# Four-layer graph network: the third edge stage's third vector product on ScalarE, and the node stages' normalisation one turn later

## The chip, the cores and the metric

The kernel runs on one core of a Trainium2 chip. PE is TensorE, DVE is VectorE, ACT is ScalarE, POOL is GpSimd and SP is SyncE, which here issues transfers. The metric is the device time of one execution in microseconds (us); the kernel before has a median of 6918.79 us in 3 runs.

## The reference

Four message-passing layers run over a graph of 3125 nodes (160 features each: 64 scalars, then 32 vectors of 3) and 100000 edges, each followed by a residual and a layer norm without weights. The layer that the change touches most is the last one:

```python
s, v = x[:, :64], x[:, 64:].reshape(n, 32, 3)
ss, vv = s[src], v[src]
e0, e1 = sh[:, 0:1], sh[:, 1:4]
dot = einsum('eui,ei->eu', vv, e1)
out0 = C0 * (ss * e0 @ W1 + dot * INV3 @ W2)
p3 = (ss @ W3)[:, :, None] * e1[:, None, :] * INV3
p4 = einsum('eui,uw->ewi', vv * e0[:, :, None], W4) * INV3
p5 = einsum('eui,uw->ewi', cross(vv, e1[:, None, :]), W5) * INV6
m = concatenate([out0, (C1 * (p3 + p4 + p5)).reshape(-1, 96)], axis=1)
m_agg = segment_sum(m, dst, num_segments=n)
hs, hv = linear maps of the scalars and of the vectors of m_agg
x = layernorm(x + (x + relu(concatenate([hs, hv]))))
```

The dot product and the cross product of the far node's vector `vv` with the edge's vector `e1` need all nine products of their components.

## The kernel before

The edges lie sorted in memory. `edge_loop` is one edge stage; it runs three times: e1 (kind "conv", layer 2), e2 ("plain", layer 3) and e3 ("cross", layer 4). Each has 220 steps of 512 edges, 4 edges (`q`) in each of 128 partitions. In a step:

- SP loads the edges' records (`e_recs`). ACT turns the far nodes' numbers into whole numbers (`e_far`, L1008), two steps ahead.
- POOL issues 4 indirect DMAs (L997), the gathers: each fetches one row of the node table for each of 128 edges into `e_rows`. It waits for `e_far` of the step and for the slot of 10 steps ago to be free.
- ACT (`scale_rows`) waits for the rows and scales them by the edge's scalar into `e_msg`: in e3 two activations for each `q` (L1038, L1039).
- DVE makes a matrix of zeros and ones that says which node of the tile each edge belongs to (`e_hot`, L1100), waits for the rows, and then, in e3, makes three products `e_prod` of the far vector with one component of the edge vector each (L1122), one outer product (L1126), and from the products the dot product (L1132, L1137) and the cross product (L1135, three subtractions), into `e_msg`. Then it makes the next step's `e_rel` (L1090) and adds the sum of the step before into `acc` (L1084; one operand lies in PSUM).
- PE waits for both parts of the messages and sums them by node: 8 matmul passes of 128x384 (L1228) into `e_agg_ps`.

All operands of L1100, L1122, L1126, L1132, L1135 and L1137 lie in SBUF. Each engine runs its own instructions in the order of the code; semaphores alone tie them together.

`node_stage` follows e1 (n1) and e3 (n3). It runs over 25 tiles of 128 nodes. For tile t, PE turns the sums (`n_aggT_ps`, `n_vecT_ps`), ACT copies them (`turned`), PE multiplies (`n_lin_ps`); in n3 ACT applies the relu (`n_a_nat`). DVE makes `n_y`, its statistics and `n_mv`; ACT takes the square root (`n_sd`, L2038); DVE takes the reciprocal (L2081) and normalises into `n_xnew` (L2091). In n1 PE and ACT then prepare the next table row (`n_nT`, `n_next_ps`, `n_trow`); in n3 SP stores `n_xnew`. Before, DVE does all of this for tile t in one turn, and ACT copies tile t+2 ahead of the root of tile t.

Of the kernel before, what the change touches and what calls it, by code (L numbers as in the profile page):

```python
# [6 lines left out]
F32 = mybir.dt.float32  # L7
# [902 lines left out]
def edge_loop(net, tag, kind, rec, sched, table, acc, C, key=0):  # L910
# [8 lines left out]
    with net.stage() as c:  # L919
# [5 lines left out]
        msg = net.sb(f"{tag}_msg", [P, 2, JB, MC], F32, c)  # L925
        prod = net.sb(f"{tag}_prod", [P, 3, JB, VD], F32, c)
        agg_ps = [net.ps(f"{tag}_agg_ps{s}", [P, 512], c) for s in range(2)]
        if kind == "conv":
            scaled = net.sb(f"{tag}_scaled", [P, 2, JB, D], F32, c)
            w0f = net.sb(f"{tag}_w0f", [P, JB, S0], F32, c)  # L930
            dot = net.sb(f"{tag}_dot", [P, JB, V0], F32, c)
            recT = net.sb(f"{tag}_recT", [JB * W, 2, P], F32, c)
            hidT = net.sb(f"{tag}_hidT", [2 * S0, 2, JB // 2, P], F32, c)
            recT_ps = net.ps(f"{tag}_recT_ps", [JB * W, P], c)
            hid_ps = net.ps(f"{tag}_hid_ps", [2 * S0, JB // 2, P], c)
            w_ps = [net.ps(f"{tag}_w_ps{s}", [P, 2, 2, 256], c) for s in range(2)]
# [66 lines left out]
        def _(act):  # L1003
# [20 lines left out]
            def scale_rows(j, u):  # L1024

                i = SL * j + u
                act.wait_ge(gathered[u], 64 * j + 64)
                if has(j, u, -2):

                    act.wait_ge(dve_msgs if kind == "conv" else agg_done, i - 1)  # L1030
                for q in range(JB):
                    by = recs[:, u, q, dist:dist + 1]
                    if kind == "plain":
                        last = act.activation(msg[:, u % 2, q, 0:D], rows[:, u, q, 0:D], ACT.Copy, scale=by)  # L1034
                    elif kind == "conv":
                        last = act.activation(scaled[:, u % 2, q, :], rows[:, u, q, 0:D], ACT.Copy, scale=by)  # L1036
                    else:
                        act.activation(msg[:, u % 2, q, 0:S0], rows[:, u, q, 0:S0], ACT.Copy, scale=by)  # L1038
                        last = act.activation(  # L1039
                            msg[:, u % 2, q, VD:4 * VD].rearrange("p (k f) -> p k f", k=3)[:, :, 0:V0],  # L1040
                            rows[:, u, q, S0:D].rearrange("p (f k) -> p k f", k=3), ACT.Copy, scale=by)
                last.then_inc(act_msgs, 1)
# [27 lines left out]
        def _(dve):  # L1070
# [22 lines left out]
            def body(j, u):  # L1093
# [24 lines left out]
                elif kind == "cross":  # L1118

                    vk = r[:, :, S0:D].rearrange("p j (f k) -> p j k f", k=3)  # L1120
                    for b in range(3):
                        last = dve.tensor_tensor(prod[:, b, :, :].rearrange("p j (k f) -> p j k f", k=3), vk,  # L1122
                                                 e3[:, :, b:b + 1].unsqueeze(3).broadcast_to([P, JB, 3, V0]), ALU.mult)
                    last.then_inc(prod_ready, 1)
# [2 lines left out]
                                      e3.unsqueeze(3).broadcast_to([P, JB, 3, V0]), ALU.mult)  # L1127

                    def p(a, b):
                        return prod[:, b, :, a * V0:(a + 1) * V0]  # L1130
                    dve.wait_ge(prod_ready, 2 * i + 1)
                    dve.tensor_tensor(out[:, :, S0:VD], p(0, 0), p(1, 1), ALU.add).then_inc(prod_ready, 1)  # L1132
                    for k in range(3):
                        a, b = (k + 1) % 3, (k + 2) % 3
                        dve.tensor_tensor(o3[:, :, k, 2 * V0:3 * V0], p(a, b), p(b, a), ALU.subtract)  # L1135
# [662 lines left out]
def node_stage(net, tag, kind, nxt, lay, prep, acc, C, table, out):  # L1798
# [3 lines left out]
    with net.stage() as c:  # L1802
# [11 lines left out]
        a_nat = net.sb(f"{tag}_a_nat", [P, 2, D], F32, c)  # L1814
        y = net.sb(f"{tag}_y", [P, 2, D], F32, c)
        stats = net.sb(f"{tag}_stats", [P, 6], F32, c)
        mv = net.sb(f"{tag}_mv", [P, 2], F32, c)
        sd = net.sb(f"{tag}_sd", [P, 1], F32, c)
        rstd = net.sb(f"{tag}_rstd", [P, 1], F32, c)
        by_count = net.sb(f"{tag}_by_count", [P, NT], F32, c)  # L1820
        alpha = net.sb(f"{tag}_alpha", [P, 1], F32, c)
        nT = net.sb(f"{tag}_nT", [S0, 4 * P], F32, c)
# [31 lines left out]
        def tiles(eng, body):  # L1854

            body(0, 0)
            body(0, 1)
            with eng.Fori(1, NJT - 1) as j:  # L1858
                body(j, 0)
                body(j, 1)  # L1860
            body(NJT - 1, 0)
            body(NJT - 1, 1)
            body(NJT, 0)
# [7 lines left out]
        def ahead(part, j, u, by):  # L1871

            if not isinstance(j, int) or 2 * j + u + by < NT:
                part(j + (u + by) // 2, (u + by) % 2)
# [109 lines left out]
        def _(act):  # L1984
# [47 lines left out]
            def body(j, u):  # L2032
                t = 2 * j + u
                if kind == "cross":
                    ahead(relu, j, u, 1)
                ahead(turned, j, u, 2)
                act.wait_ge(var_ready, t + 1)
                act.activation(sd[:, :], mv[:, 1:2], ACT.Sqrt, bias=net.eps[:, 0:1]).then_inc(sd_ready, 1)  # L2038
                if nxt is not None and has(j, u, -1):
                    prepare(*prev(j, u))  # L2040
            tiles(act, body)
# [4 lines left out]
        def _(dve):  # L2046
# [1 line left out]
            CHAIN = 2  # L2048
            START = 3 if kind == "conv" else 0

            def body(j, u):
                t = 2 * j + u
                n_own = [0]

# [4 lines left out]
                    dve.wait_ge(dve_step, CHAIN * t + START + n_own[0])  # L2059

                ys, lin = y[:, u, :], lin_ps[u]
                if kind == "conv":
                    b = net.base[:, bass.ds(t, 1), :].rearrange("p a f -> p (a f)")
                    by = by_count[:, bass.ds(t, 1)]
                    dve.wait_ge(lin_done, t + 1)
                    step(dve.tensor_scalar(alpha[:, :], lin[:, S0:S0 + 1], by, by, ALU.mult, ALU.mult))
                    dve.scalar_tensor_tensor(ys[:, 0:S0], lin[:, 0:S0], alpha[:, :], b[:, 0:S0], ALU.mult, ALU.add)
                    step(dve.scalar_tensor_tensor(v_of(ys[:, S0:D]), k_of(lin[:, S0 + 1:D + 1]), alpha[:, :],
                                                  v_of(b[:, S0:D]), ALU.mult, ALU.add))
                else:  # L2070
                    x = net.xres[:, bass.ds(t, 1), :].rearrange("p a f -> p (a f)")
                    dve.wait_ge(relu_ready, t + 1)
                    step(dve.scalar_tensor_tensor(ys, x, 2.0, a_nat[:, u, :], ALU.mult, ALU.add))  # L2073
# [2 lines left out]
                stats_count.up(1 if kind == "conv" else CHAIN)  # L2076
                dve.wait_ge(loaded[0], 16)
                dve.wait_ge(a_ready if kind == "conv" else dve_step, stats_count.reg)
                dve.bn_aggr(mv[:, :], stats[:, :]).then_inc(var_ready, 1)  # L2079
                dve.wait_ge(sd_ready, t + 1)  # L2080
                dve.reciprocal(rstd[:, :], sd[:, :]).then_inc(rstd_ready, 1)  # L2081
                dve.wait_ge(rstd_ready, t + 1)
                if has(j, u, -2):
                    if nxt is not None:
# [2 lines left out]
                        dve.wait_ge(stored[u], 16 * j)  # L2087
                if nxt is not None:
                    dve.tensor_scalar(net.xres[:, bass.ds(t, 1), :].rearrange("p a f -> p (a f)"), ys,
                                      mv[:, 0:1], rstd[:, 0:1], ALU.subtract, ALU.mult)  # L2090
                dve.tensor_scalar(xnew[:, u, :], ys, mv[:, 0:1], rstd[:, 0:1], ALU.subtract, ALU.mult)\  # L2091
                    .then_inc(x_new, 1)
            if kind == "conv":

                counts = acc[:, 0:NT, 4 * VD:C].rearrange("p t o -> p (t o)")
# [5 lines left out]
                                         ALU.mult, ALU.mult).then_inc(dve_step, 1)  # L2101
                dve.wait_ge(dve_step, 3)
            tiles(dve, body)


def gnn_kernel(nc, ins, out):
# [164 lines left out]
```

## Time and profile before

| | us |
|---|---|
| median of 3 runs (lowest, highest) | 6918.79 (6917.27, 6943.16) |
| the profiled execution's own time | 6887.79 |
| its span in the trace | 6886.0 |
| of it edge stage e3 (5520 to 6776) | 1256 |
| of it node stages n1 and n3 (3535 to 3680, 6776 to 6886) | 145 + 110 |

The profile is one execution's record of every engine. An instruction's duration is in us in a timeline and in ns as the mean of a group. The idle time in front of an instruction is put down to what released it; "issue" means that the engine waited for nothing that the profile shows. PEclk is the granted TensorE clock: 1.0 is 2.4 GHz, 0.5 is 1.2 GHz.

### The profile page before, as it was taken

How to read it: one execution, taken by the hardware profiler on the slowest of the kernel's cores; microseconds unless marked ns; L12 is line 12 of the kernel's file. 1: busy time of each engine (PE TensorE's matmuls, PEld its weight loads, DVE VectorE, ACT ScalarE, POOL GpSimd, SP SyncE). 2: the span in 40 equal slices, each digit the busy share in tenths (PEclk: the TensorE clock that was granted, in tenths of full speed). 3: DMA queues.
4: the chain of work that ended last, by engine and by line, in shares of the span. 5: the costliest groups of instructions: out<-in, count | busy, mean ns of one | idle time of the engine just before them, and what ended most of it. 6: DMA issues, size and time to landing. Idle time of an engine off the chain costs nothing. (4 is left out here: it accounts for less than half of the span.)

```text
span 6886.0 us, 107196 instructions
## 1 busy us (share of the span) xinstructions
PE 5204.4 (76%) x23276; PEld 3137.1 (46%) x23277; DVE 4925.0 (72%) x11158; ACT 1960.8 (28%) x6698; POOL 3575.3 (52%) x3482
## 2 busy tenths in 40 slices
PE   5177777769899888888877777777799856666666
PEld 4033333359555455555555555555455433333335
DVE  9777777767677789999944555555477787887884
ACT  2132222200111233333322222222111144444443
POOL 0177777710000177777724777777100077777771
PEclk9998888889999899999967888898899978888886
DMA  2344444479333233333342333334433222222234
GB/s 66 93 142 137 135 135 135 135 238 299 121 106 109 77 86 87 88 87 86 86 54 62 77 76 76 76 76 73 83 113 118 90 78 75 77 80 76 79 78 60
DMA packets 680302, 693.36 MB, mean 101 GB/s; under 512 B 343397, under 2 KB 589907, under 8 KB 680047
## 3 DMA queue, kind: packets, MB, share of 16 engines
q0 software_dynamic: 166656, 344.94, 19.0%
q1 hardware_dynamic: 427094, 286.00, 14.2%
q10 hardware_dynamic: 86438, 61.09, 3.7%
q8 instruction: 48, 0.79, 0.0%
q14 instruction: 66, 0.54, 0.0%
HBM read 555.46 MB, written 113.95 MB: 97 GB/s over the span
## 5 line engine op out<-in xcount | busy, mean ns | idle before, releaser
L997 POOL DMA_INDIRECT e_rows<-table,e_far x2640 | 2726.9, 1033 | 2612.9 <-ACT e_far L1008 1812.7
L1228 PE MATMUL e_agg_ps<-e_msg,e_hot 128*128 128x385 f32 (+1 forms) x3520 | 1439.3, 558 | 553.5 <-DVE e_msg L1137 470.2
L1228 PEld LDWEIGHTS e_agg_ps<-e_msg,e_hot 128*128 128x128 f32 x3520 | 719.9, 215 | 1178.1 <-issue 892.9
L765 POOL DMA_INDIRECT made<-sp_made,sp_place x832 | 846.8, 1018 | 562.0 <-DVE sp_made L736 317.9
L625 PE MATMUL sp_row_ps<-tab,sp_hotT 128*128 x1664 | 779.7, 624 | 335.7 <-DVE sp_hotT L708 335.4
L1222 PE MATMUL e_agg_ps<-e_msg,e_hot 128*128 128x288 f32 x1760 | 680.2, 473 | 177.6 <-DVE e_msg L1117 177.2
L625 PEld LDWEIGHTS sp_row_ps<-tab,sp_hotT 128*128 128x128 f32 x1664 | 351.8, 220 | 762.9 <-issue 762.9
L1217 PE MATMUL e_agg_ps<-e_rows,e_hot 128*128 128x160 f32 x1760 | 446.8, 340 | 142.8 <-DMA e_rows<-table,e_far 126.4
L1034 ACT ACTIVATE e_msg<-e_rows,e_recs 128x160 f32<-128x160 f32 x880 | 304.8, 416 | 865.1 <-DMA e_rows<-table,e_far 865.1
L1122 DVE TENSOR_TENSOR e_prod<-e_rows,e_recs 128x384 f32<-128x384 f32 x660 | 402.1, 665 | 204.0 <-DMA e_rows<-table,e_far 203.1
L1217 PEld LDWEIGHTS e_agg_ps<-e_rows,e_hot 128*128 128x128 f32 x1760 | 373.1, 219 | 315.1 <-issue 176.0
L1111 DVE TENSOR_TENSOR e_prod<-e_rows,e_recs 128x384 f32<-128x384 f32 x220 | 123.0, 559 | 545.8 <-DMA e_rows<-table,e_far 545.8
L1038 ACT ACTIVATE e_msg<-e_rows,e_recs 128x64 f32<-128x64 f32 x880 | 296.5, 337 | 725.2 <-DMA e_rows<-table,e_far 721.4
L1036 ACT ACTIVATE e_scaled<-e_rows,e_recs 128x160 f32<-128x160 f32 x880 | 304.6, 416 | 686.0 <-DMA e_rows<-table,e_far 686.0
L1100 DVE TENSOR_TENSOR e_hot<-ramp,e_rel 128x512 f32<-128x512 f32 x660 | 453.1, 686 | 0.6
L1222 PEld LDWEIGHTS e_agg_ps<-e_msg,e_hot 128*128 128x128 f32 x1760 | 330.1, 219 | 224.8 <-ACT e_msg L1034 223.8
L1084 DVE TENSOR_TENSOR acc<-acc,e_agg_ps 128x385 f32 (+2 forms) x660 | 379.5, 575 | 61.2 <-issue 16.4
L1727 DVE TENSOR_TENSOR n_even<-n_xrep,n_arep 128x2048 f32<-128x2048 f32 x104 | 238.1, 2290 | 207.5 <-PE n_us_ps L1412 153.6
L1039 ACT ACTIVATE e_msg<-e_rows,e_recs 128x96 f32<-128x96 f32 x880 | 359.4, 408 | 0.0
L904 PE MATMUL e_agg_ps<-e_recs,e_hot 128*128 128x192 f32 x1760 | 308.1, 334 | 59.7 <-DVE e_hot L886 57.4
L904 PEld LDWEIGHTS e_agg_ps<-e_recs,e_hot 128*128 128x128 f32 x1760 | 282.5, 189 | 85.8 <-DVE e_hot L886 75.1
L665 ACT ACTIVATE sp_by_dist<-sp_row_ps,sp_recs 128x160 f32<-128x160 f32 x832 | 268.2, 390 | 180.9 <-PE sp_row_ps L625 171.2
(343 smaller groups left out, 7932.5 us busy)
## 6 DMA issues: line engine op xcount, KB each, us to landing
e_recs<-made SPq DMA_DIRECT2D x220, 400.0 KB
n_xrep<-n_flat SPq DMA_DIRECT2D x520, 128.0 KB
sp_keyb<-dst_row ACTq DMA_DIRECT2D x416, 128.0 KB
e_rows<-table,e_far POOLq DMA_INDIRECT x2640
n_arep<-n_flat SPq DMA_DIRECT2D x260, 128.0 KB
e_recs<-rec_dst SPq DMA_DIRECT2D x440, 46.0 KB
made<-sp_made,sp_place POOLq DMA_INDIRECT x832
sp_recs<-rec_dst SPq DMA_DIRECT2D x416, 23.0 KB
```

The source lines that it names most:

```text
L625: last = pe.matmul(row_ps[pair(u, h)][:, n, 0:FW], hotT[:, u % SK, 2 * h + n, :], tab[:, bass.ds(t, 1), :].rearrange("p a f -> p (a f)"), ...
L765: pool.indirect_dma_start(made, bass.IndirectOffsetOnAxis(ap=place[:, u, q:q + 1], axis=0), to[:, u % SO, q, :], None).then_inc(stored[u % ...
L904: last = pe.matmul(agg_ps[m][:, 0:C], hot[:, m, q, :], recs[:, u, q, AW:AW + C], start=(q == 0), stop=(q == JB - 1))
L997: pool.indirect_dma_start(rows[:, u, q, :], None, table[0:NT * P, :], bass.IndirectOffsetOnAxis(ap=far[:, u, q:q + 1], axis=0))\
L1034: last = act.activation(msg[:, u % 2, q, 0:D], rows[:, u, q, 0:D], ACT.Copy, scale=by)
L1039: last = act.activation(msg[:, u % 2, q, VD:4 * VD].rearrange("p (k f) -> p k f", k=3)[:, :, 0:V0], rows[:, u, q, S0:D].rearrange("p (f k) ...
L1084: dve.tensor_tensor(to, to, agg_ps[u % 2][:, 0:C], ALU.add).then_inc(acc_added, 1)
L1100: dve.tensor_tensor(hot[:, m, :, :], net.ramp[:, :].unsqueeze(1).broadcast_to([P, JB, P]), rel[:, m, :].unsqueeze(2).broadcast_to([P, JB, ...
L1122: last = dve.tensor_tensor(prod[:, b, :, :].rearrange("p j (k f) -> p j k f", k=3), vk, e3[:, :, b:b + 1].unsqueeze(3).broadcast_to([P, JB ...
L1217: pe.matmul(agg_ps[m][:, 0:D], hot[:, m, q, :], rows[:, u, q, 0:D], start=(q == 0), stop=False, skip_group_check=True)
L1222: last = pe.matmul(agg_ps[m][:, D:C], hot[:, m, q, :], msg[:, m, q, :], start=False, stop=(q == JB - 1), skip_group_check=True)
L1228: last = pe.matmul(agg_ps[m][:, 0:C], hot[:, m, q, :], msg[:, m, q, 0:C], start=(q == 0), stop=(q == JB - 1))
```

## The change

In e3 DVE makes two of the three products, with the first and second component of the edge vector. The third is made by ACT, as 4 activations with the component as their scale, into a new tile `e_prod_act` with two buffers, ahead of ACT's other work on those rows. DVE waits for it before the three subtractions. In both node stages `body` on DVE is cut in two: `residual` of tile t (up to `n_mv`) runs ahead of `norm` of tile t-1 (from the reciprocal on), ACT takes the root of tile t ahead of copying tile t+2, and `n_mv`, `n_sd` and `n_rstd` get a second buffer.

```diff
@@ edge_loop @@
+        if kind == "cross":
+            prod_act = net.sb(f"{tag}_prod_act", [P, 2, JB, VD], F32, c)
+            act_prods = net.sem(f"{tag}_act_prods", c)
...
@@ edge_loop, scalar: scale_rows @@
                 if has(j, u, -2):
 
                     act.wait_ge(dve_msgs if kind == "conv" else agg_done, i - 1)
+                if kind == "cross":
+                    for q in range(JB):
+                        last = act.activation(prod_act[:, u % 2, q, :].rearrange("p (k f) -> p k f", k=3),
+                                              rows[:, u, q, S0:D].rearrange("p (f k) -> p k f", k=3), ACT.Copy,
+                                              scale=recs[:, u, q, vec + 2:vec + 3])
+                    last.then_inc(act_prods, 1)
                 for q in range(JB):
                     by = recs[:, u, q, dist:dist + 1]
...
@@ edge_loop, vector: body @@
-                    for b in range(3):
+                    for b in range(2):
                         last = dve.tensor_tensor(prod[:, b, :, :].rearrange("p j (k f) -> p j k f", k=3), vk,
                                                  e3[:, :, b:b + 1].unsqueeze(3).broadcast_to([P, JB, 3, V0]), ALU.mult)
...
                     def p(a, b):
-                        return prod[:, b, :, a * V0:(a + 1) * V0]
+                        of = prod_act[:, m, :, :] if b == 2 else prod[:, b, :, :]
+                        return of[:, :, a * V0:(a + 1) * V0]
                     dve.wait_ge(prod_ready, 2 * i + 1)
                     dve.tensor_tensor(out[:, :, S0:VD], p(0, 0), p(1, 1), ALU.add).then_inc(prod_ready, 1)
+                    dve.wait_ge(act_prods, i + 1)
                     for k in range(3):
...
@@ node_stage, scalar: body @@
                 if kind == "cross":
                     ahead(relu, j, u, 1)
+                act.wait_ge(var_ready, t + 1)
+                if has(j, u, -2):
+                    act.wait_ge(rstd_ready, t - 1)
+                act.activation(sd[:, u:u + 1], mv[:, u, 1:2], ACT.Sqrt, bias=net.eps[:, 0:1]).then_inc(sd_ready, 1)
                 ahead(turned, j, u, 2)
-                act.wait_ge(var_ready, t + 1)
-                act.activation(sd[:, :], mv[:, 1:2], ACT.Sqrt, bias=net.eps[:, 0:1]).then_inc(sd_ready, 1)
...
@@ node_stage, vector @@
-            def body(j, u):
+            def residual(j, u):
...
+                if has(j, u, -2):
+                    dve.wait_ge(x_new, t - 1)
...
-                dve.bn_aggr(mv[:, :], stats[:, :]).then_inc(var_ready, 1)
+                dve.bn_aggr(mv[:, u, :], stats[:, :]).then_inc(var_ready, 1)
+
+            def norm(j, u):
+                t = 2 * j + u
+                ys = y[:, u, :]
                 dve.wait_ge(sd_ready, t + 1)
-                dve.reciprocal(rstd[:, :], sd[:, :]).then_inc(rstd_ready, 1)
+                dve.reciprocal(rstd[:, u:u + 1], sd[:, u:u + 1]).then_inc(rstd_ready, 1)
...
+            def body(j, u):
+                residual(j, u)
+                if has(j, u, -1):
+                    norm(*prev(j, u))
...
             tiles(dve, body)
+            norm(NJT, 0)
```

DVE in one step of e3, from the first product on; before:

```order
L1122 TENSOR_TENSOR e_prod<-e_rows,e_recs 128x384 x3
L1126 TENSOR_TENSOR e_msg<-e_rows,e_recs 128x4x3x32
L1132 TENSOR_TENSOR e_msg<-e_prod 128x4x32
L1135 TENSOR_TENSOR e_msg<-e_prod 128x4x32 x3
L1137 TENSOR_TENSOR e_msg<-e_msg,e_prod 128x4x32
L1090 TENSOR_SCALAR e_rel<-e_recs,dst_tbase 128x4
```

and now:

```order
L1131 TENSOR_TENSOR e_prod<-e_rows,e_recs 128x384 x2
L1135 TENSOR_TENSOR e_msg<-e_rows,e_recs 128x4x3x32
L1142 TENSOR_TENSOR e_msg<-e_prod 128x4x32
L1146 TENSOR_TENSOR e_msg<-e_prod_act,e_prod 128x4x32
L1146 TENSOR_TENSOR e_msg<-e_prod,e_prod_act 128x4x32
L1146 TENSOR_TENSOR e_msg<-e_prod 128x4x32
L1148 TENSOR_TENSOR e_msg<-e_msg,e_prod_act 128x4x32
L1099 TENSOR_SCALAR e_rel<-e_recs,dst_tbase 128x4
```

One of the three products is gone, and two subtractions and the last addition read ACT's tile. A line's number is 9 to 11 higher here.

ACT in one step of e3, from the next step's numbers on; before:

```order
L1008 ACTIVATE e_far<-e_recs 128x4
L1038 ACTIVATE e_msg<-e_rows,e_recs 128x64
L1039 ACTIVATE e_msg<-e_rows,e_recs 128x3x32
L1038 ACTIVATE e_msg<-e_rows,e_recs 128x64
L1039 ACTIVATE e_msg<-e_rows,e_recs 128x3x32
```

and now:

```order
L1011 ACTIVATE e_far<-e_recs 128x4
L1036 ACTIVATE e_prod_act<-e_rows,e_recs 128x96 x4
L1047 ACTIVATE e_msg<-e_rows,e_recs 128x64
L1048 ACTIVATE e_msg<-e_rows,e_recs 128x3x32
L1047 ACTIVATE e_msg<-e_rows,e_recs 128x64
L1048 ACTIVATE e_msg<-e_rows,e_recs 128x3x32
```

Four activations stand ahead of the eight that make messages (the pair L1038 and L1039, now L1047 and L1048, comes four times in a step).

DVE in the loop of n3 (`n_y` is the residual, `n_rstd` and `n_xnew` the norm); before:

```order
L2073 ISA
L2073 SCALAR_TENSOR_TENSOR n_y<-xres,n_a_nat 128x160
L2059 ISA
L2075 BN_STATS n_stats<-n_y 128x6
L61 REGISTER_ALU
L2079 BN_AGGR n_mv<-n_stats 128x2
L2081 RECIPROCAL n_rstd<-n_sd 128x1
L2087 REGISTER_ALU
L2091 TENSOR_SCALAR n_xnew<-n_y,n_mv,n_rstd 128x160
L2072 REGISTER_ALU
```

and now:

```order
L2087 REGISTER_ALU
L2088 ISA
L2088 SCALAR_TENSOR_TENSOR n_y<-xres,n_a_nat 128x160
L2072 ISA
L2090 BN_STATS n_stats<-n_y 128x6
L61 REGISTER_ALU
L2094 BN_AGGR n_mv<-n_stats 128x2
L2099 ISA
L2100 RECIPROCAL n_rstd<-n_sd 128x1
L2106 REGISTER_ALU
L2110 TENSOR_SCALAR n_xnew<-n_y,n_mv,n_rstd 128x160
```

The norm that follows `n_mv` is now that of the tile before.

## Rows read from the trace of the kernel before

**Rows 1.** Page: busy us of each engine (share of the span) xinstructions.

```profile
PE 5204.4 (76%) x23276; PEld 3137.1 (46%) x23277; DVE 4925.0 (72%) x11158; ACT 1960.8 (28%) x6698; POOL 3575.3 (52%) x3482
```

**Rows 2.** Busy us by stage; columns in its first row.

```profile
core 0: us, PE busy (x) PEld busy (x) DVE busy (x) ACT busy (x) POOL busy (x), PEclk, DMA share, GB/s
...
2370.00:3535.00 1165.00, 1010.26 (x4630) 606.87 (x4631) 1028.50 (x2206) 438.98 (x1543) 852.19 (x880) 0.98 0.35 84
3535.00:3680.00 145.00, 123.67 (x492) 90.95 (x491) 51.01 (x200) 48.40 (x174) 0.00 (x0) 0.50 0.13 46
3680.00:4890.00 1210.00, 885.28 (x3524) 665.17 (x3524) 637.65 (x1323) 326.70 (x1100) 902.53 (x880) 0.88 0.35 74
...
5520.00:6776.00 1256.00, 799.24 (x1755) 395.79 (x1756) 1015.05 (x2640) 531.95 (x1977) 967.41 (x875) 0.83 0.33 77
6776.00:6886.00 110.00, 81.43 (x337) 68.13 (x335) 33.23 (x126) 31.91 (x128) 0.00 (x0) 0.52 0.18 63
```

**Rows 3.** Groups, third edge stage: count | busy us, mean ns | idle before, releaser.

```profile
L997 POOL DMA_INDIRECT e_rows<-table,e_far x869 | 960.3, 1105 | 270.5 <-issue 263.6 <-ACT e_far L1008 6.9
L1228 PE MATMUL e_agg_ps<-e_msg,e_hot 128*128 128x384 f32 x1744 | 793.5, 611 | 447.2 <-DVE e_msg L1137 447.1
L1122 DVE TENSOR_TENSOR e_prod<-e_rows,e_recs 128x384 f32<-128x384 f32 x651 | 396.7, 665 | 203.0 <-DMA e_rows<-table,e_far 202.1
...
L1039 ACT ACTIVATE e_msg<-e_rows,e_recs 128x96 f32<-128x96 f32 x868 | 354.5, 408 | 0.0
L1038 ACT ACTIVATE e_msg<-e_rows,e_recs 128x64 f32<-128x64 f32 x868 | 292.5, 337 | 715.0 <-DMA e_rows<-table,e_far 711.2 <-PE e_agg_ps L1228 3.8
...
L1100 DVE TENSOR_TENSOR e_hot<-ramp,e_rel 128x512 f32<-128x512 f32 x218 | 149.3, 685 | 0.4
...
L1126 DVE TENSOR_TENSOR e_msg<-e_rows,e_recs 128x384 f32<-128x384 f32 x217 | 119.3, 550 | 0.0
```

**Rows 4.** Gathers of all three edge stages: duration ns min/median/max.

```profile
L997 POOL DMA_INDIRECT e_rows<-table,e_far x2640: 942/947/3089, 2375.9 to 6758.6; - x189
```

**Rows 5.** Timeline, a step of that stage: start us, us, what, idle before.

```profile
6161.03 1.83 DVE L1122 TENSOR_TENSOR e_prod<-e_rows,e_recs 128x384 f32<-128x384 f32 x3 [1.12 <-DMA e_rows<-table,e_far]
...
6162.30 1.37 POOL L997 DMA_INDIRECT e_rows<-table,e_far  x1 [0.30 <-issue]
...
6163.25 0.28 DVE L1132 TENSOR_TENSOR e_msg<-e_prod 128x128 f32<-128x128 f32 x1
...
6163.97 1.19 POOL L997 DMA_INDIRECT e_rows<-table,e_far  x1 [0.30 <-issue]
6164.06 0.28 DVE L1137 TENSOR_TENSOR e_msg<-e_msg,e_prod 128x128 f32<-128x128 f32 x1
...
6165.08 0.68 DVE L1100 TENSOR_TENSOR e_hot<-ramp,e_rel 128x512 f32<-128x512 f32 x1
6165.46 1.12 POOL L997 DMA_INDIRECT e_rows<-table,e_far  x1 [0.30 <-issue]
```

**Rows 6.** Timeline, another step of that stage.

```profile
6176.07 0.94 POOL L997 DMA_INDIRECT e_rows<-table,e_far  x1 [0.30 <-issue]
...
6178.71 1.82 DVE L1122 TENSOR_TENSOR e_prod<-e_rows,e_recs 128x384 f32<-128x384 f32 x3 [1.33 <-DMA e_rows<-table,e_far]
...
6181.08 1.74 POOL L997 DMA_INDIRECT e_rows<-table,e_far  x1 [0.30 <-issue]
...
6181.71 0.30 DVE L1137 TENSOR_TENSOR e_msg<-e_msg,e_prod 128x128 f32<-128x128 f32 x1
```

**Rows 7.** Waits, first node stage: waiter, releaser: us in total, times, longest.

```profile
DVE n_rstd L2081 <- ACT n_sd L2038: 56.1, 17, 3.3
...
ACT n_trow L1986 <- PE n_next_ps L1934: 13.3, 17, 0.8
```

**Rows 8.** Waits, last node stage.

```profile
DVE n_rstd L2081 <- ACT n_sd L2038: 43.0, 19, 2.4
ACT n_a_nat L2018 <- PE n_lin_ps L1958: 34.1, 18, 2.0
```

More of the change, by code:

```diff
@@ L1816, in node_stage @@
         stats = net.sb(f"{tag}_stats", [P, 6], F32, c)
-        mv = net.sb(f"{tag}_mv", [P, 2], F32, c)
-        sd = net.sb(f"{tag}_sd", [P, 1], F32, c)
-        rstd = net.sb(f"{tag}_rstd", [P, 1], F32, c)
+        mv = net.sb(f"{tag}_mv", [P, 2, 2], F32, c)
+        sd = net.sb(f"{tag}_sd", [P, 2], F32, c)
+        rstd = net.sb(f"{tag}_rstd", [P, 2], F32, c)
         by_count = net.sb(f"{tag}_by_count", [P, NT], F32, c)
@@ L2089, in body @@
                     dve.tensor_scalar(net.xres[:, bass.ds(t, 1), :].rearrange("p a f -> p (a f)"), ys,
-                                      mv[:, 0:1], rstd[:, 0:1], ALU.subtract, ALU.mult)
-                dve.tensor_scalar(xnew[:, u, :], ys, mv[:, 0:1], rstd[:, 0:1], ALU.subtract, ALU.mult)\
+                                      mv[:, u, 0:1], rstd[:, u:u + 1], ALU.subtract, ALU.mult)
+                dve.tensor_scalar(xnew[:, u, :], ys, mv[:, u, 0:1], rstd[:, u:u + 1], ALU.subtract, ALU.mult)\
                     .then_inc(x_new, 1)
+            def body(j, u):
+                residual(j, u)
+                if has(j, u, -1):
+                    norm(*prev(j, u))
             if kind == "conv":
```

## The prediction

> **What bounds the kernel now.** I read the busy shares first, then the stages, then the stage of the first edit, and there one step at a time. Over the whole span PE and DVE are the busiest, 76% and 72%, and POOL has 52% [rows 1]; that is an average over stages with different limits and settles nothing. The first edit sits in the third edge stage, 1256 us of 6886 [rows 2]. There DVE is busy for 1015 us and PE for 799, so taking work from DVE looks like a direct gain. The groups of that stage say otherwise [rows 3]. In a window of 1240 us POOL spends 960.3 us in 869 gathers and 270.5 us between them, together 1230.8 us, 99% of it; of the 270.5 all but 6.9 is its own issue time. So POOL never waits for anybody. DVE does: 202.1 us ahead of its products for the gathered rows, ACT 711.2 us for the same, and PE 447 us for DVE's messages. The chain of a step is gather, then DVE and ACT, then PE, and the gathers set the pace: a step costs 4 x (1.105 + 270.5 / 869) = 4 x 1.416 = 5.66 us, and 220 steps make 1246 us.
>
> A gather has a bare price of 0.942 to 0.947 us, the least and the median of all 2640 [rows 4]. The third stage's mean is 1.105. Four bare gathers with 0.30 us of issue each would make a step of 5.00 us, so 0.66 us a step or 145 us in the stage is time in which a gather runs long; in the gathers alone it is 869 x 0.158 = 137 us. What makes them long can be read off a step [rows 5]. The gather of 6162.30 took 1.37, 0.42 more than bare; the third product ended at 6161.03 + 1.83 = 6162.86, which is 6162.30 + 0.13 + 0.42. The gather of 6163.97 took 0.24 more: 6163.97 + 0.13 + 0.24 = 6164.34, the end of the dot product's last addition. The gather of 6165.46 took 0.17 more, up to 6165.76, the end of the 0/1 matrix. In another step [rows 6] the gather of 6181.08 took 1.74: 0.80 more, up to 6182.01, where the run of small operations ends. So a gather needs something about 0.13 us after its start that a vector operation with both operands in SBUF holds until its end. DVE's busy share alone does not do it: in the first edge stage DVE is busy for 1028 us of 1165, more than here, yet its gathers take 852.19 / 880 = 0.968 us [rows 2]; most of its products there read one operand from PSUM.
>
> The Trainium skill (page "SBUF — State Buffer", section "Who interferes with whom") says that a DVE instruction with two SBUF inputs contends with a GpSimd instruction that reads SBUF; these rows agree. The same section infers that descriptor generation is not stalled by such a tensor_tensor; by that the edit would be worth nothing on POOL, and here the rows speak against it.
>
> **The change part by part.** *The product that DVE loses.* One L1122, 1.83 / 3 = 0.61 us from start to start [rows 5], 220 times, 134 us of DVE time. None of it is on the path as DVE time, since DVE waits 202 us for rows in front of these very products [rows 3]. What it can change is how often a gather is held, and I cost this in two ways.
>
> By lengths: a gather that meets an operation of length L at a random point waits L/2, so a step's operations hold in proportion to the sum of L x L / 2. Three products of 0.665 give 0.66, the outer product of 0.550 gives 0.15, the run of small ones from 6163.25 to 6164.34 (1.09) gives 0.59, the 0/1 matrix of 0.685 gives 0.24 [rows 3, 5]; sum 1.64. Without one product it is 1.42, 13% less: 137 x 0.13 = 18 us gained.
>
> By places: the meeting is not random, since DVE starts when the last gather's rows land: that gather ran from 6176.07 to 6177.01, and DVE started at 6178.71, 1.70 later [rows 6]. Take that end as 0. In a step without a hold the gathers start at 0.31, 1.57, 2.82 and 4.07, each needing its hold-free moment 0.13 later. Before, the fourth meets the run of small operations (3.9 to 5.0), and the 0/1 matrix (5.7 to 6.4) is clear of the next first gather, at 5.3, unless a hold came before it. Now everything behind the second product is 0.6 earlier: outer product 2.8 to 3.4, run 3.3 to 4.4, 0/1 matrix 5.1 to 5.8. After a 5.0 us step the first gather then meets the matrix (0.38 held), which puts the second into the first product (0.28), and the third into the run (nothing, or 0.80); the fourth is free: a step of 5.66 to 6.46. After such a long step the first two are free, the third comes just as the outer product starts (nothing, or 0.44) and the fourth meets the run's end (0.21 if the third was free): 5.21 to 5.44. A pair has a mean of 5.44 to 5.95 against 5.66 now: between 220 x 0.22 = 48 us gained and 220 x 0.29 = 64 us lost. Of the two waits in doubt the 0.80 makes the width. Half of all gathers show no hold at all [rows 4], so I take it at a third, and the 0.44 too: 5.44 + (0.80 + 0.23) / 6 = 5.61, 11 us gained. Between 18 and 11 I take 14 us.
>
> *The product that ACT gains.* Four activations of 96 columns, at most 0.408 each as L1039 has [rows 3], 1.63 us a step. ACT is busy 531.95 / 220 = 2.42 us a step [rows 2]; 2.42 + 1.63 = 4.05 is under even the bare 5.00, so ACT does not become the bound. DVE's new wait: the subtractions came 6163.25 + 0.20 - 6161.03 = 2.42 after the first product and now would come at 1.81, ACT's product is done at 1.63 or sooner: not last, by 0.2 us. If it were, behind the wait stand the run, the next `e_rel`, the add into `acc` and the matrix, and PE waits for the run. ACT's messages, 4.05 after the rows at most, do come later than DVE's last addition did (6164.34 - 6161.03 = 3.31), so PE starts up to 0.74 us later. PE has 799 / 220 = 3.63 us of work in a step and waits for the rest, and a gather's slot is given back 10 steps on: cost once, under 1 us, at the stage's end. The gathers' own numbers (`e_far`) are made by ACT behind this work, two steps ahead: 4.05 us behind a landing that lies 10 us ahead of the gather that needs them. Covered; the 6.9 us that POOL waits for them now could grow by a few us.
>
> *The node stages.* DVE waits 56.1 us in 17 tiles of n1 and 43.0 us in 19 tiles of n3 for ACT's root [rows 7, 8]; the edit removes most of that wait. But PE, which sets the pace of both, does not wait for DVE: its waits are for ACT's `n_nT` and `n_vecT`. The root moves ahead of the copies of tile t+2, where ACT stands idle for PE; its input is a turn old by then. The rows that `norm` gives up one turn later are asked for by PE (n1) and by SP's stores (n3) with that turn to spare. Cost and gain nothing, but for the last tile, where the norm no longer stands ahead of the last residual: under 0.5 us gained, and the same amount lost if the last two norms queue.
>
> **The sum.** Third edge stage -14, node stages 0: 14 us less. The profiled execution took 6887.79, 1.8 us more than its span, and lies 31 us under the median of the runs; the difference is carried over to the median: 6918.8 - 14 = 6905 us.
>
> **The rivals.** *The holds mostly go* (chance 0.15): if both waits in doubt fall away nearly always, a step comes to 5.44 us, 48 us gained: 6871; the floor of 5.00 a step, 145 us, would give 6774. For it: DVE holds less in all. Against it: the gathers wander into a new operation as soon as an old one lets them go.
>
> *The run of small operations is met in every second step* (0.10): the third gather starts when the run is under way and waits through to its end, 0.80, and the outer product holds it in the other: 5.95 a step, 64 us lost: 6983. It decides when the third gather starts more than about 0.1 us after the dot product's first addition. For it: the run is 0.6 earlier, just where the third gather of a delayed step starts. Against it: gathers that start at such an edge are not always held.
>
> *DVE was the bound after all* (0.03): 134 us gained, 6785. Against it stand 202 us of DVE waiting for rows.
>
> *The holds have another cause* (0.05), a queue or a ring of transfers, and by it the 137 us stay: 6919. Beside it stands the skill's inference named above. The row sums to the hundredth of a us speak against it.
>
> **How the numbers follow.** The forecast, little change, has 0.67. Its own range is the pair's bounds without their extremes, about -35 to +25 us around the median, and the runs shown already spread over 26 us. The range of 6865 to 6950 leaves out the far parts of the rivals. Half a per cent, 35 us, is about what a measurement of this kernel tells from no change: faster 0.22, same 0.68, slower 0.10.
>
> **What would show it.** Right: in the third edge stage POOL still fills 99% of the window, the mean gather stays between 1.05 and 1.13 us, DVE's wait for rows grows by about 0.5 us a step, ACT's by less than its new work, and holds sit on the outer product and the matrix. Wrong: a mean gather under 1.03 or over 1.18, POOL waiting for `e_far`, PE's waits put down to ACT with POOL waiting too, or a node stage that is shorter by more than 3 us.

## The result and the profile after

The changed kernel takes 6864.95 us (median of 4 runs, 6862.41 to 6871.92), the kernel before in the same comparison 6920.61 us (4 runs, 6917.27 to 6943.16). The ratio is 0.9918, with a 95% interval of 0.9905 to 0.9932: about 56 us faster, where 14 were forecast. The time lies 0.05 us under the lower end of the range.

The page's busy line of the changed kernel (busy us, share of the span, instructions), against [rows 1]:

```profile
PE 5189.3 (76%) x23276; PEld 3131.3 (46%) x23277; DVE 4797.9 (70%) x10938; ACT 2237.5 (33%) x7578; POOL 3531.7 (51%) x3482
```

DVE has 127 us less, ACT 277 us more. POOL, whose instructions are the same 3482, has 44 us less, and that is the first sign of where the gain is. By stage, against [rows 2] (same columns; the third edge stage ends earlier now, so its window does too):

```profile
3535.00:3680.00 145.00, 120.67 (x469) 88.81 (x470) 49.80 (x191) 45.79 (x156) 0.00 (x0) 0.51 0.14 48
3680.00:4890.00 1210.00, 883.10 (x3543) 660.94 (x3543) 639.22 (x1336) 330.98 (x1117) 896.95 (x880) 0.88 0.37 74
5520.00:6745.00 1225.00, 777.51 (x1738) 390.86 (x1739) 888.71 (x2400) 801.82 (x2836) 936.34 (x880) 0.85 0.35 79
```

The second edge stage's gathers, which the change doesn't touch, take 897 us as against 903. In the third stage 880 gathers take 936.34, 1.064 each, where [rows 2] had 967.41 / 875 = 1.106. The groups of that stage, in a window of 1210 us (count | busy us, mean ns | idle before, releaser), against [rows 3]:

```profile
L1000 POOL DMA_INDIRECT e_rows<-table,e_far x874 | 930.3, 1064 | 280.4 <-issue 215.7 <-ACT e_far L1011 46.3 <-PE e_agg_ps L1239 18.3
L1239 PE MATMUL e_agg_ps<-e_msg,e_hot 128*128 128x384 f32 x1732 | 775.1, 603 | 447.8 <-ACT e_msg L1048 356.7 <-DVE acc L1093 68.4 <-DVE e_msg L1148 22.3
...
L1036 ACT ACTIVATE e_prod_act<-e_rows,e_recs 128x96 f32<-128x96 f32 x868 | 296.9, 413 | 413.4 <-DMA e_rows<-table,e_far 402.7 <-PE e_agg_ps L1239 10.7
...
L1131 DVE TENSOR_TENSOR e_prod<-e_rows,e_recs 128x384 f32<-128x384 f32 x434 | 272.4, 669 | 277.3 <-DMA e_rows<-table,e_far 277.3
...
L1146 DVE TENSOR_TENSOR e_msg<-e_prod_act,e_prod 128x128 f32<-128x128 f32 x217 | 61.5, 284 | 0.0
```

POOL still fills the window: 930.3 + 280.4 = 1210.7. Its idle time is 0.32 us a gather (0.31 before); much of the time now put down to ACT or PE is the issue time of 0.30 under another name. DVE waits 277 us for rows instead of 202. The subtraction that reads ACT's product has 0.0 in front of it. PE's wait is as long as before, 448 us as against 447, but mostly put down to ACT; so the granted clock of the stage, 0.85 as against 0.83, does not explain the gain.

So the stage is still a row of gathers, with shorter holds. I measure the stage from the start of its first gather to the end of its last, and as holds the time of each gather above the bare 0.947. A hold is given to the DVE operation whose end lies 0.82 us ahead of the gather's end (0.947 less the 0.13 of [rows 5]); those under 0.03 us are left out of the last four columns. This gives, in us, with the traces of the experiments below among them:

| trace | stage | holds | ended by the products | outer product | run of small ones | 0/1 matrix |
|---|---|---|---|---|---|---|
| before, the trace read | 1245.7 | 138.8 | 41.8 | 16.4 | 56.9 | 21.7 |
| before, another run | 1272.8 | 164.7 | 53.8 | 14.4 | 69.8 | 27.0 |
| old edge stage, new node stages | 1266.4 | 156.3 | 50.1 | 15.9 | 62.0 | 28.4 |
| after | 1218.2 | 103.0 | 27.2 | 15.6 | 25.3 | 33.8 |
| after, another run | 1210.2 | 97.0 | 27.7 | 12.0 | 24.5 | 31.5 |
| new edge stage, old node stages | 1213.1 | 99.3 | 28.2 | 14.2 | 21.1 | 34.2 |

With the old edge stage a stage takes 1262 us on average, with the new one 1214: 48 of the 56 us. The holds that end with the run of small operations fall by 39 us on average, those of the products by 21, and those of the matrix grow by 7. Two traces of one kernel can differ by 27 us here, and the one that the forecast was read from is the shortest of the three. From the last gather to the kernel's end it is 118.6 us after and 122.5 before, and these 4 us are not the node stage's either: 119.4 with the new edge stage and the old node stages, 121.8 the other way round.

### The profile page after: what moved, and what is told of

Same layout as the page of the kernel before. It is cut to its first block and busy times, and to the rows that moved or that the text cites. A ratio compares the mean times of both kernels' runs of the same rounds, so it can differ in the third digit from the quotient of the medians.

```text
span 6865.6 us, 107950 instructions
## 1 busy us (share of the span) xinstructions
PE 5189.3 (76%) x23276; PEld 3131.3 (46%) x23277; DVE 4797.9 (70%) x10938; ACT 2237.5 (33%) x7578; POOL 3531.7 (51%) x3482
## 3 DMA queue, kind: packets, MB, share of 16 engines
q1 hardware_dynamic: 427094, 286.00, 14.6%
## 5 line engine op out<-in xcount | busy, mean ns | idle before, releaser
L1000 POOL DMA_INDIRECT e_rows<-table,e_far x2640 | 2685.9, 1017 | 2635.1 <-ACT e_far L1011 1865.3
L1239 PE MATMUL e_agg_ps<-e_msg,e_hot 128*128 128x385 f32 (+1 forms) x3520 | 1424.2, 554 | 535.9 <-ACT e_msg L1048 362.3
L1120 DVE TENSOR_TENSOR e_prod<-e_rows,e_recs 128x384 f32<-128x384 f32 x220 | 122.8, 558 | 545.7 <-DMA e_rows<-table,e_far 545.7
L1131 DVE TENSOR_TENSOR e_prod<-e_rows,e_recs 128x384 f32<-128x384 f32 x440 | 276.2, 669 | 284.6 <-DMA e_rows<-table,e_far 284.6
L1036 ACT ACTIVATE e_prod_act<-e_rows,e_recs 128x96 f32<-128x96 f32 x880 | 301.0, 413 | 421.7 <-DMA e_rows<-table,e_far 411.0
L1048 ACT ACTIVATE e_msg<-e_rows,e_recs 128x96 f32<-128x96 f32 x880 | 360.0, 409 | 0.0
```

Of the source, the lines that this page charges most:

```text
L1000: pool.indirect_dma_start(rows[:, u, q, :], None, table[0:NT * P, :], bass.IndirectOffsetOnAxis(ap=far[:, u, q:q + 1], axis=0))\
L1048: last = act.activation(msg[:, u % 2, q, VD:4 * VD].rearrange("p (k f) -> p k f", k=3)[:, :, 0:V0], rows[:, u, q, S0:D].rearrange("p (f k) ...
L1239: last = pe.matmul(agg_ps[m][:, 0:C], hot[:, m, q, :], msg[:, m, q, 0:C], start=(q == 0), stop=(q == JB - 1))
```

## The experiments

Ratios are to the kernel before on the same chip, with 95% intervals.

**One part alone.** The new edge stage with the old node stages, and the new node stages with the old edge stage. The edits are the `edge_loop` hunks and the `node_stage` hunks of the diff above.

> The changed third edge stage with the node stages of the kernel before. If the gain lies in the gathers' holds of that stage alone, this gains what the whole change gained, 45 to 60 us, and the mean gather of the third edge stage comes to 1.06 us. If the later normalisation carries part of it, this gains less than 40 us.

> The new node stages with the edge stage of the kernel before. If PE sets the pace of the node stages, the time is that of before within 5 us and the two stages keep their 145 and 110 us. If the wait of DVE for the root was on the path, 25 tiles in each of two stages at up to 2 us a tile give 20 to 50 us less.

Measured: 6848.77 us, 0.991 [0.9896, 0.9924] for the edge stage; 6910.95 us, 1.0004 [0.999, 1.0018] for the node stages. The whole gain is the edge stage's.

**Both kernels again,** for a second trace of each.

> The kernel before, unchanged, for a second trace. If the trace read for the prediction stands for the timed runs, the third edge stage again holds its gathers for 139 us in all and lasts 1246 us. If that trace was a lucky one, as its time of 6888 beside a median of 6920 suggests, the holds here come to 160 to 175 us.

> The changed kernel, unchanged, timed in the same rounds as its two parts: 50 to 60 us under before, and the sum of the two parts if they do not touch each other.

Measured: one run of before at 6912.94 us; after 6851.67 us, 0.9911 [0.9897, 0.9924]. Their traces are in the table. The trace that the forecast was read from was the lucky one: its twin has holds of 164.7 us, within the 160 to 175 named for that case.

**The third product gone, and nothing on ACT.**

```diff
-                    for b in range(3):
+                    for b in range(2):
...
-                        return prod[:, b, :, a * V0:(a + 1) * V0]
+                        return prod[:, min(b, 1), :, a * V0:(a + 1) * V0]
```

> The kernel before with the third product left out on DVE and nothing put in its place on ACT; the subtractions and the last addition read the second product instead, so the output is not the reference's. If the gain is the shorter row of holding operations on DVE, this gains what the changed edge stage gains, 45 to 65 us, with 95 to 105 us of holds in that stage, and the third stage's last steps lose the 8 us that ACT's longer work puts into them. If ACT's later messages cost something in every step, this is faster than the changed kernel by more than 20 us.

Measured: 6837.56 us, 0.992 [0.9901, 0.994]. The stage took 1200.8 us with holds of 89.1, where 95 to 105 were expected. The output is not the reference's, since the third product is left out. The gain comes from DVE's side. That ACT's new work gives some of it back is not shown: the stage is 9 to 17 us shorter than in the three traces with ACT's product, but it is one trace, and the ratios of the whole kernel, 0.992 and 0.9911, do not differ. The waits for `e_far` in the last steps, which were expected to lose 8 us without ACT's longer work, are still there: 10.5 us.

**Hold-free operations.** The question is whether two operands in SBUF are what holds a gather. First the vector of numbers that the 0/1 matrix is compared with is copied to PSUM in the second and third edge stage, from the changed kernel:

```diff
+            ramp = net.ps(f"{tag}_ramp_ps", [P, 512], c)
...
+                dve.tensor_copy(ramp[:, 0:P], net.ramp[:, :]).then_inc(acc_zero, 1)
...
-                dve.tensor_tensor(hot[:, m, :, :], net.ramp[:, :].unsqueeze(1).broadcast_to([P, JB, P]),
+                dve.tensor_tensor(hot[:, m, :, :], ramp[:, 0:P].unsqueeze(1).broadcast_to([P, JB, P]),
```

Then, in the third stage, also the edge's vector, the second product and the sum of two products lie in PSUM, so that every large operation has one operand there; once from the changed kernel and once from the kernel before, with all three products on DVE:

```diff
+                    dve.tensor_copy(vec_ps[:, :, 0:3], recs[:, u, :, vec:vec + 3]).then_inc(vec_ready, 1)
...
-                e3 = recs[:, u, :, vec:vec + 3]
+                e3 = vec_ps[:, :, 0:3] if kind == "cross" else recs[:, u, :, vec:vec + 3]
...
-                        last = dve.tensor_tensor(prod[:, b, :, :].rearrange("p j (k f) -> p j k f", k=3), vk,
+                        last = dve.tensor_tensor(prods[b].rearrange("p j (k f) -> p j k f", k=3), vk,
...
-                    dve.tensor_tensor(out[:, :, S0:VD], p(0, 0), p(1, 1), ALU.add).then_inc(prod_ready, 1)
+                    dve.tensor_tensor(sum_ps[:, :, 0:V0], p(0, 0), p(1, 1), ALU.add).then_inc(prod_ready, 1)
...
-                    dve.tensor_tensor(out[:, :, S0:VD], out[:, :, S0:VD], p(2, 2), ALU.add).then_inc(dve_msgs, 1)
+                    dve.tensor_tensor(out[:, :, S0:VD], sum_ps[:, :, 0:V0], p(2, 2), ALU.add).then_inc(dve_msgs, 1)
```

> The changed kernel with a copy of the row of column numbers (ramp) in PSUM in the second and third edge stage, so that the 0/1 matrix reads one operand from PSUM. If an operation with both operands in SBUF is what holds a gather, the second edge stage, where nearly all holds end with that matrix, loses nearly all of its 63 us, the third 10 to 40 of its 100: 60 to 100 us under the changed kernel, 6750 to 6790 us. If the holds have another cause (a queue, a ring of transfers), both stages keep them and the time stays within 10 us of the changed kernel.

> As after_ramp, and in the third edge stage the edge vector (copied by DVE ahead of the wait for the rows), the second product and the sum of two products lie in PSUM as well, so that all but one short subtraction read one operand from PSUM. If the operand places decide, the mean gather there falls under 0.97 us and the stage to 1110 to 1150 us: 6690 to 6740 us. If DVE's length decides, the stage stays at 1210 us.

> The same placing in PSUM in the kernel before, with all three products on DVE. If the third product costs only by holding gathers, this is as fast as after_nohold within 20 us. If its length on DVE costs in itself, it is slower than after_nohold by up to 0.6 us in each of 220 steps, 130 us.

Measured: 6730.44 us, 0.9753 [0.9734, 0.9772], with the matrix alone; 6693.70 us, 0.971 [0.969, 0.9729], and 6695.33 us, 0.9711 [0.9691, 0.973], with all of it. With the matrix alone the second edge stage loses its holds. This is its row of the busy us by stage:

```profile
3680.00:4890.00 1210.00, 835.14 (x3821) 601.24 (x3821) 657.33 (x1346) 338.04 (x1136) 832.98 (x880) 0.96 0.38 79
```

880 gathers in 832.98 us are 0.947 each, as against 1.026 before (902.53 / 880, [rows 2]); DVE's work is no less, 657 us as against 638. The third stage, from its first gather to the end of its last, falls too, to 1148.3 us with holds of 34.9. So some 65 us of its holds go, where the expectation had 10 to 40, and the time came out under the 6750 to 6790 that were expected: the matrix alone accounts for only half of them (31 to 34 us in the table), the rest was on operations that had not been changed. The third stage's gathers with all of it, in the group of POOL in a window that holds the whole stage, first from the changed kernel and then from the kernel before:

```profile
L1009 POOL DMA_INDIRECT e_rows<-table,e_far x880 | 833.6, 947 | 930.2 <-ACT e_far L1020 665.3 <-issue 262.7 <-PE e_agg_ps L1255 2.1
```

```profile
L1006 POOL DMA_INDIRECT e_rows<-table,e_far x880 | 832.6, 946 | 933.4 <-ACT e_far L1017 668.7 <-issue 264.7
```

No gather is held, whether DVE makes two products or three: stages of 1117 and 1114 us, 5.07 to 5.08 a step, close to the floor of 5.00. (The 665 and 669 us are the time between the second and the third stage.) Without holds the change is worth nothing. Both of these beat the two kernels, by some 200 us against before and 140 against after.

**Length or place.** Two theories of why one product less takes 36 to 68 us of holds away. By length, the time in which DVE can hold falls. By place, the run of small operations comes 0.6 us earlier and fewer gathers wait through it. From the kernel before, the third product alone is made hold-free (it reads the edge's vector from PSUM), with nothing moved:

```diff
+                    dve.tensor_copy(vec_ps[:, :, 0:3], recs[:, u, :, vec:vec + 3]).then_inc(vec_ready, 1)
...
+                        by = vec_ps if b == 2 else e3
...
-                                                 e3[:, :, b:b + 1].unsqueeze(3).broadcast_to([P, JB, 3, V0]), ALU.mult)
+                                                 by[:, :, b:b + 1].unsqueeze(3).broadcast_to([P, JB, 3, V0]), ALU.mult)
```

Or only the run is made hold-free, by the `prods[b]` and `sum_ps` lines of the diff above.

> Third edge stage as before, all three products on DVE, but the third product reads the edge vector from a copy in PSUM (one copy of 128x12 a step is added on DVE). DVE's work and the places of all that follows stay as they were; only the holds by this one product can go. Theory A (what counts is how long operations with both operands in SBUF last in all): the same gain as the forecast by lengths and as the change, since the same product is freed: 20 to 55 us, 0.992 to 0.997. Theory B (what counts is that the run of small operations now begins 0.6 us earlier, so that fewer gathers wait through it): the run stays where it was, its holds stay within 55 to 70 us, and only holds that end on the products shrink: gain 0 to 20 us, 0.997 to 1.0.

> Third edge stage as before, all three products on DVE, but the second product and the sum of the first two diagonal terms are written to PSUM, so that all operations of the run of small ones but one subtraction read one operand from PSUM; the products, the outer product and the 0/1 matrix still read SBUF alone, and nothing moves. Theory B: the holds that end with the run, 57 to 70 us in the traces of the kernel before, go; part comes back on the operations met later: gain 30 to 60 us, 0.991 to 0.996, about as much as the change gives. Theory A (length alone; the run is 0.59 of 1.64 in the sum of squares): 0.36 x 139 to 165 = 50 to 59 us; so a gain under 20 us would speak against both, and third_free is what tells them apart.

Measured: the third product hold-free gives 6898.97 us, 0.9993 [0.9977, 1.0009]. The run hold-free gives 6769.32 us, 0.9808 [0.9788, 0.9827], about 133 us. With the third product hold-free the stage takes 1253.2 us and its holds are 141.3, within the spread of before: the holds that end on the products fall to 19.9, those that end with the run rise to about 88. The run begins 2.21 us after the first product (median), as before; in the changed kernel and in the one with two products and nothing on ACT it is 1.64 and 1.63. A step in its timeline (start us, us, what, idle before):

```profile
6166.38 0.65 DVE L1129 TENSOR_TENSOR e_prod<-e_rows,e_vec_ps 128x384 f32<-128x384 f32 x1
6166.96 0.54 DVE L1133 TENSOR_TENSOR e_msg<-e_rows,e_recs 128x384 f32<-128x384 f32 x1
6167.42 0.27 DVE L1139 TENSOR_TENSOR e_msg<-e_prod 128x128 f32<-128x128 f32 x1
6167.56 1.77 POOL L1000 DMA_INDIRECT e_rows<-table,e_far  x1 [0.30 <-issue]
6167.62 0.68 DVE L1142 TENSOR_TENSOR e_msg<-e_prod 128x128 f32<-128x128 f32 x3
6168.23 0.27 DVE L1144 TENSOR_TENSOR e_msg<-e_msg,e_prod 128x128 f32<-128x128 f32 x1
```

The gather of 6167.56 needs its moment at 6167.69, when the first subtraction has just begun, and takes 1.77: it waits to 6168.51, the end of the run at 6168.23 + 0.27. That is the wait of [rows 6], 0.82 here. A step of the changed kernel, where the run has moved forward:

```profile
6164.42 0.28 DVE L1142 TENSOR_TENSOR e_msg<-e_prod 128x128 f32<-128x128 f32 x1
...
6165.03 0.28 DVE L1146 TENSOR_TENSOR e_msg<-e_prod 128x128 f32<-128x128 f32 x1
6165.16 0.96 POOL L1000 DMA_INDIRECT e_rows<-table,e_far  x1 [0.30 <-issue]
...
6165.23 0.28 DVE L1148 TENSOR_TENSOR e_msg<-e_msg,e_prod_act 128x128 f32<-128x128 f32 x1
...
6166.24 0.68 DVE L1109 TENSOR_TENSOR e_hot<-ramp,e_rel 128x512 f32<-128x512 f32 x1
6166.43 1.31 POOL L1000 DMA_INDIRECT e_rows<-table,e_far  x1 [0.30 <-issue]
```

Here the gather comes 0.74 into the run and is not held (0.96); the next one meets the matrix and waits 0.36, to 6166.92, its end. With the run hold-free, the gathers of that stage (same columns as the groups):

```profile
L1001 POOL DMA_INDIRECT e_rows<-table,e_far x864 | 839.1, 971 | 272.4 <-issue 261.1 <-ACT e_far L1012 11.3
```

All holds together are 21.5 us there, though products, outer product and matrix read SBUF as before. The run's 57 to 70 us are gone, and the others, 82 and 95 us in the two traces of before, fell with them to 21.5: a gather that has waited through the run puts the ones behind it into the matrix and the next products. Without the third product's holds the time falls to 0.992 where what follows moves forward (two products, nothing on ACT), and by nothing that can be measured where it stays (0.9993; by its interval 16 us at most). So it is the place of the later operations against the gathers that decides, of the run above all, and not the length of one product by itself. Both expectations missed a size: the run's holds were to stay at 55 to 70 with the third product hold-free and rose to 88, and the run hold-free was to give 30 to 60 us and gave 133.

## Why the prediction was wrong, point by point

**What bounds the kernel: right.** POOL's gathers set the pace of the third edge stage, before and after, and POOL fills the window in both.

**What holds a gather: right, and shown.** With one operand of the large operations in PSUM the holds go (together under 1 us), though DVE's work is no less: 946 and 947 ns a gather. From the kernel before, DVE's operations of that stage sum to 1234 us with these operands as against 1195. The section "Who interferes with whom" of the page "SBUF — State Buffer" in the Trainium skill says that such an instruction contends with a GpSimd instruction that reads SBUF, and the traces agree. The same section infers that descriptor generation is not stalled by a tensor_tensor; the gathers here, 1.106 us each with two SBUF operands and 0.947 without, speak against that.

**The product that DVE loses, by lengths: wrong.** The -18 us supposed that holds shrink with the sum of L x L / 2. The run with the third product hold-free takes away just that term and gains nothing that can be measured (0.9993, at most 16 us by its interval).

**The same product, by places: the step that failed.** The layout was right in the main, its two waits in doubt were mis-sized. "Of the two waits in doubt the 0.80 makes the width. Half of all gathers show no hold at all [rows 4], so I take it at a third, and the 0.44 too." In the trace of after 69 gathers need their moment as the run's first subtraction begins, and 9 of them wait to the run's end, 13%; in the other two traces with the new edge stage it is 7 of 77 and 10 of 79. In before it is 36 of 112, a third indeed, and 44 of 88 and 44 of 94 in the other two traces with the old edge stage: a third is about the odds of the old place, not of the new one. The 0.44 did not happen where I had put it: of 80 gathers in after that need their moment in the first 0.15 us of the outer product none waits through it, 58 are free, and 22 wait for the end of the product ahead of it, under 0.1 us. With 13% and nothing my own formula gives a step of 5.44 + 0.80 x 0.13 / 2 = 5.49, 220 x 0.17 = 37 us gained.

Measured are 1218.2 / 220 = 5.54 in that trace and 5.50 in the other. That the formula comes so near is in part luck, as the layout lacks a path that 41 of the 220 steps take in the trace of after: the matrix holds the first gather, the second goes free, and the third comes later in the outer product and waits for its end, 14.6 us in all. Why a gather that comes as a run begins is let through more often now than before stays open. ACT's product and DVE's new wait for it are not the reason, since with two products and nothing on ACT it is 8 of 82 that wait to the run's end.

**The carry to the median: wrong by about 16 us.** The forecast set its -14 against the one trace read and took the trace's distance from the median as fixed. That trace was one with few holds: 138.8 us, where two other traces of the old edge stage have 164.7 and 156.3, and its stage is 16 us shorter than the mean of the three. The stages of the three traces with the new edge stage lie within 8 us of each other. The formula's 37 and these 16 make 53 us; the stages measured give 48 of the 56.

**The product that ACT gains: right but for the end of the stage.** ACT does not become the bound: 802 us of work in a stage of 1218, still 403 us of waiting for rows. Its four activations take 1.36 to 1.39 us in the timeline (at most 1.63 was allowed), and DVE does not wait for them. `e_far` was to cost "a few us" more. The idle time of POOL above its 0.30 a gather is 14.0 us in the stage, 5.7 before. It sits in the last 8 steps, where the timeline of POOL shows it:

```profile
6696.02 0.94 POOL L1000 DMA_INDIRECT e_rows<-table,e_far  x1 [2.40 <-ACT e_far L1011]
...
6702.89 0.95 POOL L1000 DMA_INDIRECT e_rows<-table,e_far  x1 [1.70 <-ACT e_far L1011]
...
6710.52 0.94 POOL L1000 DMA_INDIRECT e_rows<-table,e_far  x1 [2.94 <-ACT e_far L1011]
```

The kernel before has such waits in its last 4 steps. But these 8 us are not all ACT's: the other two traces with the old edge stage have 6.9 and 8.9 us of such idle time, the other two with the new one 11.9 and 12.6, and the run with two products and nothing on ACT has 10.5, in its last 7 steps. Between it and the changed edge stage lie 1 to 4 us; what makes the rest stays open.

**The node stages: right.** DVE's wait for the root is gone. The first node stage's waits, where [rows 7] had `n_rstd` first with 56.1 us:

```profile
DVE n_alpha L2081 <- PE n_lin_ps L1969: 79.5, 24, 5.6
ACT n_aggT L1997 <- PE n_vecT_ps L1929: 49.8, 24, 13.0
...
ACT n_trow L1997 <- PE n_next_ps L1945: 16.4, 21, 0.8
```

DVE's wait now stands ahead of the next tile, for PE, and the time is what it was: 1.0004 for the node stages alone, and 172.5 us from the first edge stage's last gather to the second one's first, as against 171.1.

**The rivals.** That both waits in doubt fall away nearly always had 0.15 and a time of 6871 us; of the two waits that is about what happened, though the rival's name was too strong, since 97 to 103 us of holds are left. That its time lies so near is partly luck: a step came to 5.50 to 5.54 and not 5.44, from a base that is longer than the 5.66 of the trace read. The run of small operations met in every second step (0.10) went the other way. DVE was not the bound: it waits 277 us for rows, and a kernel with all its work and no holds is as fast as one with a product less and no holds. Another cause of the holds is ruled out by the hold-free kernels.

**What was to show it.** The mean gather of 1.064 lies in the 1.05 to 1.13 that was named. DVE's wait for rows grew by (277.3 - 202.1) / 217 = 0.35 us a step instead of 0.5, since the steps themselves became shorter. ACT's wait for rows did not grow at all: it fell from 711 to 403 us, as ACT's new work fills it. Holds sit on the matrix and on the outer product, as said, but as much again on the products and the run (27 and 25 us).

## What to carry to other kernels

Where POOL issues indirect DMAs back to back, look first at which DVE operations read two operands from SBUF: one operand in PSUM, here a copy of 128 columns made once a stage, a copy of 12 in each step and two tiles of intermediate results, was worth 2.9% where a whole product less on DVE was worth 0.8%. Where waits depend on how two engines' instructions meet, cost a shift by what it does to the place of the longest hold, which also pushes what follows into other holds, and give the new place odds of its own rather than those of the old one. And read two traces of the kernel before, if there are two, when the stage in question locks into patterns: here one lay 21 and 27 us from the others in that stage alone.

## What the runs showed of the hardware

- A run of short operations with two SBUF operands (128x128, 0.28 us each, a new one started every 0.20) can keep a gather out to its end: 0.82 us in the timeline above, from the first subtraction through the four operations that are left, as if they were one. One that comes as the first subtraction begins doesn't always wait so long: in the changed kernel 60 of 69 are held by no more than 0.04 us.
- A DVE tensor_tensor with one operand in PSUM doesn't hold a gather: in the trace of before all 69 gathers that need their moment in the addition into `acc` (0.55 us, L1084) take the bare time, although its other operand and its result lie in SBUF.
- A gather that needs its moment in the first 0.15 us of a step's first product, with nothing running ahead of it on DVE, is not held by it: 94 of 94 before, 48 of 48 after. The outer product is alike in the changed kernel: it holds none of the 80 in its first 0.15 us, and 46 of the 49 that come within the next 0.10.
- Holds come in chains: freeing the run of small operations alone took away its own 57 to 70 us of holds and some 60 to 75 us of holds on the other operations, which still read SBUF alone.
